# Delta scan on 32x32 tiles: the state stationary, 128-column movers, all gram steps ahead of the scan

### What is the reference?

```python
def step(S, inp):
    qt, kt, vt, at, bt = inp
    v_hat = jnp.einsum('bij,bi->bj', S, kt)
    err = vt - v_hat
    S = at[:, None, None] * S + bt[:, None, None] * (kt[:, :, None] * err[:, None, :])
    o = jnp.einsum('bij,bi->bj', S, qt)
    return (S, o)
S0 = jnp.zeros((BH, DK, DV), x.dtype)
_, O = lax.scan(step, S0, (Q, K, V, alpha, beta))
```

### What does the change do?

Three products of a group become two with 128 columns each. The state becomes the stationary operand, and one matmul of 64 columns per tile, row tile and chunk gives both the next sums and the outputs. DVE multiplies by the decays and then turns each 32x32 block. All 16 gram steps go ahead of the scan, the PE program has one part of preparation (and one part of the solve's application) per chunk, and the PSUM banks of the gram steps serve the scan later. The solve becomes a sequence of outer products in place. The lanes are loaded by four DMAs per step instead of one, the solved matrices by eight instead of one, straight into a tile that GpSimd cleared. The scaling by the write table moves to GpSimd for every step. The tile `q` and the tile `kv` become one tile `qkv`.

```diff
-    MATRICES = STEPS_OF_UNIT
-    EARLY = 10
+    QUADS = ROW_TILES
+    STEP_GROUPS = STEP // W
+    PAIRS_OF_SCAN = DELTA_GROUPS // 2
+    CHUNKS_OF_BLOCK = CHUNKS // BLOCKS
     FIRST_DVE_STEPS = 4
...
+    SOLVE_OPS = 2 + 2 * (C - 2)
+    SOLVE_AT_STEP = {7: 0, 8: 10, 9: 20}
+    EARLY_SOLVE = 14
+    WORK = (0, 1, 2, 3, 6, 7)
+    APPLY = (4, 5)
+    UW_RING = 3
+    STEP_RING = 4
+    PARTS_OF_PAIR = 4
+    PARTS_AHEAD = 5
+    HEADS_OF_PART = 2
+    T_LOADS = 2 * QUADS * 16
+    SPREAD_RING = 8
     solve_at = {}
...
-        gram = s.ps("gram", [P, ROW_TILES, BLK])
-        work = s.ps("work", [P, BANKS, BLK])
-        shared = s.ps("shared", [P, BLK])
...
+        banks = s.ps("banks", [P, 8, BLK])
...
+                    of_step = dram["delta_gram"][step].rearrange("a (g s) t -> (a g) s t", g=GROUPS_OF_BLOCK)
+                    for half in range(2):
+                        for h in range(2):
+                            at = half * W + h * C
+                            sp.dma_start(lanes[tokens(half * 2 + h, W), n % 2, z], of_step[:, half * C:(half + 1) * C, at:at + C]
+                                         ).then_inc(lanes_loaded[n % 2], 16)
...
+                def load_solved(n):
+                    sp.wait_ge(solve_stored, (n + 1) * 16)
+                    if n >= 2:
+                        sp.wait_ge(applied, UNIT_BLOCKS * (n - 1))
                     for step in range(n * STEPS_OF_UNIT, (n + 1) * STEPS_OF_UNIT):
-                        load_rows(step)
+                        of_lanes = dram["delta_solved"][step].rearrange("(k a g) (s t) -> k g s a t", k=2, g=GROUPS_OF_BLOCK, s=C)
+                        for g in range(GROUPS_OF_BLOCK):
+                            for half in range(2):
+                                sp.dma_start(spread[W * g + C * half:W * g + C * half + C, step % SPREAD_RING, :, C * half:C * half + C],
...
-                for step in range(4):
-                    load_tables(step)
+                load_tables(0)
+                load_tables(1)
...
+                for step in range(STEPS):
+                    if step + 2 < STEPS:
+                        load_tables(step + 2)
                     store_gram(step)
-                    load_tables(step + 4)
-                    if step >= 1:
+                    if 1 <= step <= 2 * STEPS_OF_UNIT:
                         load_lanes(step - 1)
-                load_lanes(7)
-                for step in (8, 9):
-                    store_gram(step)
...
+                def prepare_part(number):
+
+                    j, part = divmod(number, PARTS_OF_PAIR)
+                    w, tile = divmod(part, CT)
+                    i = 2 * j // GROUPS_OF_BLOCK
...
+                    for r in range(QUADS):
+                        to = slice(W * r, W * r + W)
+                        for place in range(2):
+                            g = (2 * j + place) % GROUPS_OF_BLOCK
+                            rows_of = slice(W * g, W * g + W)
+                            at = (w * CT + tile) * P
+                            mm = nc.tensor.matmul(banks[to, work(2 * j + place), at:at + P], uw[rows_of, i % UW_RING, w, tile * P + W * r:tile * P + W * r + W],
+                                                  movers[rows_of, i, :, :, tile, r], start=part == 0, stop=True, skip_group_check=True,
                                                   tile_position=(W * g, W * r))
-                    mm.then_inc(prepared_group, 1)
+                    if part == PARTS_OF_PAIR - 1:
+                        mm.then_inc(group_ready, 1)
...
                 def advance(chunk):
 
                     pe.wait_ge(state_ready, chunk + 1)
                     if half == 0:
                         pe.wait_ge(step_ready, group + 1)
-                    if chunk + 1 == CHUNKS:
-                        return
                     for tile in range(CT):
-                        at = 256 + tile * 64 + half * W
-                        for r in range(ROW_TILES):
+                        at = (CT + tile) * P + half * 2 * W
+                        for r in range(QUADS):
                             part = slice(W * r, W * r + W)
-                            mm = nc.tensor.matmul(work[part, group % BANKS, at:at + W], steps_of_state[part, group % BANKS, tile, half],
-                                                  state[part, chunk % 4, tile], start=False, stop=True, skip_group_check=True,
+                            mm = nc.tensor.matmul(banks[part, work(group), at:at + 2 * W], state[part, chunk % 2, tile],
+                                                  steps_of_state[part, group % STEP_RING, tile, half], start=False, stop=True, skip_group_check=True,
                                                   tile_position=(W * r, W * r))
                     mm.then_inc(sums_ready, 1)
 
-                def read(group):
-
-                    for half in range(2):
-                        for tile in range(CT):
-                            at = slice(384 + tile * 64, 384 + (tile + 1) * 64)
-                            for r in range(ROW_TILES):
-                                part = slice(W * r, W * r + W)
-                                to = work[part, group % BANKS, at].rearrange("p (h t) -> p h t", h=2)[:, :, half * C:(half + 1) * C]
-                                mm = nc.tensor.matmul(to, state[part, (2 * group + half) % 4, tile],
-                                                      steps_of_state[part, group % BANKS, tile, 2:4, half * C:(half + 1) * C],
-                                                      start=False, stop=True, skip_group_check=True, tile_position=(W * r, W * r))
-                    mm.then_inc(read_ready, 1)
-
                 for half in range(2):
-                    mm = nc.tensor.transpose(work[:, 0, tokens(half, P)], ratio_raw[:, tokens(half, P)], c["identity"][:])
+                    mm = nc.tensor.transpose(banks[:, QUADS, tokens(half, P)], ratio_raw[:, tokens(half, P)], c["identity"][:])
                 mm.then_inc(ratio_turned, 1)
-                for step in range(EARLY):
+                for step in range(STEPS):
+                    if step == 1:
+                        pe.wait_ge(ratio_ready, 2)
                     gram_of(step)
                     turn(step)
-                for tile in range(CT):
-                    apply_solved(0, tile)
-                pe.wait_ge(ratio_ready, 2)
-                for group in range(2):
-                    prepare(group)
-                for group in range(DELTA_GROUPS):
-                    i, g = divmod(group, GROUPS_OF_BLOCK)
-                    advance(2 * group)
-                    if group >= 1:
-                        read(group - 1)
-                    if g < 2 and i + 1 < BLOCKS:
-                        apply_solved(i + 1, g)
-                    if g >= 2 and i in STEPS_AT_BLOCK:
-                        gram_of(STEPS_AT_BLOCK[i][g - 2])
-                        turn(STEPS_AT_BLOCK[i][g - 2])
-                    advance(2 * group + 1)
-                    if group + 2 < DELTA_GROUPS:
-                        prepare(group + 2)
-                read(DELTA_GROUPS - 1)
+                pe.wait_ge(mix_ready, 2 * STEPS)
+                pe.wait_ge(rows_turned, STEPS)
+                for i in range(2):
+                    for k in range(CHUNKS_OF_BLOCK):
+                        apply_part(i, k)
+                for number in range(PARTS_AHEAD):
+                    prepare_part(number)
+                for chunk in range(CHUNKS):
+                    i, k = divmod(chunk, CHUNKS_OF_BLOCK)
+                    advance(chunk)
+                    if chunk + PARTS_AHEAD < PAIRS_OF_SCAN * PARTS_OF_PAIR:
+                        prepare_part(chunk + PARTS_AHEAD)
+                    if i + 2 < BLOCKS:
+                        apply_part(i + 2, k)
...
-                def copy_moving(step, heads):
...
+                def mask_step(step):
                     act.wait_ge(*scaled_at(step))
                     if step >= 2:
-
                         act.wait_ge(gram_ready, step - 1)
-                    for h in heads:
-                        for w, source in enumerate((kv[:, 0, step % 2], q[:, step % 2])):
-                            nc.scalar.activation(moving[:, step % 2, :, h, w], source[:, tokens(step // 2, STEP)].rearrange("p (a t) -> p a t", t=W),
-                                                 ACT.Copy, scale=parity[:, h:h + 1]).then_inc(moving_ready, 1)
+                    for h in range(2):
+                        nc.scalar.activation(moving[:, step % 2, :, :, h],
+                                             qkv[:, 0:2, step % 2, tokens(step // 2, STEP)].rearrange("p w (a t) -> p w a t", t=C),
+                                             ACT.Copy, scale=parity[:, h:h + 1]).then_inc(masked, 1)
 
                 def copy_gram(step):
 
-                    act.wait_ge(gram_ready, step + 1)
-                    if step >= 4:
```

(95 more changed lines are left out.)

380 lines of the change are left out of this document (163 added, 217 removed).

### Where does the old version spend its time?

How to read it: one execution, slowest core, us unless ns; L and a number is a source line. 1 busy time by engine, 2 the same in 40 slices (tenths; PEclk the granted TensorE clock), 3 DMA queues, 4 the chain that set the end, 5 groups by cost and what they waited for, 6 DMA issues and landing times. The chain is left out here.

```text
span 1328.2 us, 31863 instructions; the slowest of 8 cores (1302.3 to 1328.2 us)
## 1 busy us (share of the span) xinstructions
PE 999.3 (75%) x13868; PEld 508.7 (38%) x13868; DVE 663.1 (50%) x1232; ACT 570.9 (43%) x825; POOL 243.1 (18%) x227
## 2 busy tenths in 40 slices
PE   5789933238877777776858788899927999999555
PEld 2333412127766676674322223362202333333111
DVE  4435972354225133111554543587966777777223
ACT  4466774331422312112354753346813555555423
POOL 0000620323223112110000222254720000000003
PEclk9889865555555555555978899799957999999868
DMA  4014004450322302002101000100024444341220
GB/s 133 2 34 158 1 8 87 81 89 5 57 52 44 53 4 33 22 8 78 65 1 39 1 1 0 60 1 1 0 63 99 102 102 101 92 103 44 60 73 16
DMA packets 106723, 65.51 MB, mean 49 GB/s; under 512 B 75552, under 2 KB 91440, under 8 KB 105904
## 3 DMA queue, kind: packets, MB, share of 16 engines
q1 hardware_dynamic: 106064, 63.36, 19.8%
q0 software_dynamic: 512, 0.02, 0.0%
HBM read 29.89 MB, written 13.77 MB: 33 GB/s over the span
## 5 line engine op out<-in xcount | busy, mean ns | idle before, releaser
L1363 DVE TENSOR_REDUCE att_heads_maxima<-att_heads_peek 128x1 f32<-128x512 f32 x238 | 157.4, 688 | 70.5 <-PE att_heads_peek L1274 70.5
L1350 ACT ACTIVATE att_heads_probs<-att_heads_scores 128x1024 f32<-128x1024 f32 x128 | 130.6, 1024 | 135.2 <-PE att_heads_scores L1294 135.2
L1294 PE MATMUL att_heads_scores<-att_heads_q,att_heads_k 128*128 128x512 f16 (+1 forms) x512 | 153.0, 387 | 4.4 <-DVE att_heads_maxima L1363 3.2
L2304 DVE TENSOR_TENSOR delta_scan_state<-delta_scan_work,delta_scan_decays 128x64 f32<-128x64 f32 x127 | 28.4, 224 | 225.1 <-PE delta_scan_work L2056 224.8
L2156 ACT ACTIVATE delta_scan_halves<-delta_scan_work,delta_scan_parity 128x64 f32<-128x64 f32 x128 | 33.3, 311 | 221.7 <-PE delta_scan_work L2069 221.7
L1274 PE MATMUL att_heads_peek<-att_heads_k,att_heads_q 112*128 112x512 f16 x238 | 91.0, 386 | 25.3 <-DMA att_heads_k<-att_dot_k 25.2
L2037 PE MATMUL delta_scan_work<-delta_scan_uw,delta_scan_movers 32*32 32x32 f32 x2048 | 89.1, 240 | 8.3 <-issue 8.3
L2037 PEld LDWEIGHTS delta_scan_work<-delta_scan_uw,delta_scan_movers 32*32 32x32 f32 x2048 | 89.7, 145 | 11.5 <-issue 8.7
L2039 PE MATMUL delta_scan_work<-delta_scan_movers,delta_scan_uw 32*32 32x64 f32 x1024 | 88.6, 298 | 6.7 <-issue 6.7
L2030 PE MATMUL delta_scan_work<-delta_scan_movers,delta_scan_uw 32*32 32x128 f32 x1024 | 74.7, 412 | 16.0 <-ACT delta_scan_halves L2156 9.1
L1294 PEld LDWEIGHTS att_heads_scores<-att_heads_q,att_heads_k 128*128 128x128 f16 (+1 forms) x512 | 45.0, 99 | 101.3 <-ACT att_heads_probs L1350 52.6
(11 more groups left out here) (292 smaller groups left out, 1925.5 us busy)
## 6 DMA issues: line engine op xcount, KB each, us to landing
att_heads_k<-att_hel_k SPq DMA_DIRECT2D x96, 128.0 KB, 2.4
delta_scan_tables<-delta_tables SPq DMA_DIRECT2D x48, 128.0 KB
ffn_experts<-in_expert SPq DMA_DIRECT2D x2, 2056.0 KB
att_o<-att_heads_out_copy SPq DMA_DIRECT2D x16, 256.0 KB, 2.4
att_heads_q<-att_hel_q SPq DMA_DIRECT2D x96, 32.0 KB, 1.9
att_heads_k<-att_dot_k SPq DMA_DIRECT2D x48, 64.0 KB, 2.3
main_x<-in_x SPq DMA_DIRECT2D x4, 512.0 KB, 10.0
delta_kept_x<-main_x SPq DMA_DIRECT2D x1, 2048.0 KB, 8.4
```

The lines of the kernel that those rows point to most:

```text
L1294: mm = nc.tensor.matmul(scores[:, t % 2, j], k[0:rows, slot, number, tile * P:(tile + 1) * P], q[0:rows, slot, number], start=number == 1, ...
L1350: nc.scalar.activation(probs[:, t % PROBS], scores[:, t % 2], ACT.Exp, scale=LOGIT_SCALE).then_inc(probs_ready, 1)
L1363: nc.vector.tensor_reduce(maxima[:, tile, part:part + 1], peek_place(g), AX.X, ALU.max).then_inc(peek_read, 1)
```

### What were the times without the change?

| | |
|---|---|
| median of the runs | 1329.61 us |
| profiled execution, its own time | 1330.39 us |
| its span (slowest core) | 1328.2 us |
| spans of the eight cores | 1302.3 to 1328.2 us |
| granted TensorE clock, mean of a core | 0.762 to 0.780 |
| PE, DVE, ACT, POOL busy | 999.3, 663.1, 570.9, 243.1 us |
| instructions | 31863 |

### Faster or slower?

New time over old: 0.937, so faster.

The changed kernel takes 1248.37 us (median; 1245.62 to 1348.15) against 1329.44 us before: a ratio of 0.937, with a 95% interval from 0.929 to 0.946. It is 81 us faster. The 1348.15 us is one execution in which the cores of one die ran at a lower granted clock (0.705 to 0.723); medians here are of all four executions, ratios leave such an execution out.

A forecast was written before the change was run, and what follows sets the result against it. The prediction took PE to bound the scan and SyncE to pace the gram steps ahead of it. The scan was to shrink by 114 us and the front to grow from 95 to about 165 us: 44 us saved, 1286 us, range 1250 to 1330.

The forecast's parts named there:

- The forecast that PE bounds the scan: In the scan of the kernel before, PE was said to set the pace, busy for 247 of 322 us.
- The forecast's prices of a record: PE's scan matmuls after the change: preparation 72 us at 35 ns, state 61 us at 30 ns, application 34 us.
- the 114 us by which the scan was to shrink: Scan: predicted to take some 208 us, 1.6 us a chunk, which is 114 us less than before.
- the forecast's sum of 167 us: PE's work in the scan after the change: preparation 72 us, state 61 us and application 34 us.
- The forecast that PE's idle time stays at 7 ns a record, 41 us: Scan: the idle time before, 75 us over 10424 records or 7 ns each, was carried over, adding 41 us.
- the forecast's window: The stretch taken as the scan of the kernel before: 298 to 620 us, 322 us long.
- the 5888 records counted: PE's scan records expected after the change: 2048 of preparation, 2048 of the state and 1792 of application.
- The forecast that the chain through VectorE stays just below PE's pace: Scan: multiply and transpose were to stay just below 1.6 us a chunk, since preparation fills their gap.
- The forecast that SyncE's issuing paces the gram steps ahead of the scan: Ahead of the scan: lanes, gram store and three table loads, 0.46 + 1.56 + 6.38, some 8 us a step.
- The forecast that the part ahead of the scan grows by 70 us: Ahead of the scan: six more gram steps some 50 us, small DMAs 20 us; from 95 to about 165 us.
- The warning that each small DMA could cost SyncE 2 us: Rival ahead of the scan: growth of some 170 us instead of 70, 1385 us; slower by over 2% had chance 0.15.
- 44 forecast: Whole kernel: the predicted net saving of 44 us, giving 1286 us.

### Why the direction was right and the size wrong

**The main cause: the scan before was paced by the number of PE's matmul records, and the change cut them from 10299 to 5761.** (A record is one matmul or one pass of it; float32 leaves two.) The scan went from 319.0 to 185.4 us. Splitting each 128-column matmul of the preparation in two, with all columns unchanged, brought 1965 records and 57 us of scan back (1309.3 us in the profiled execution, against 1247.8 us); splitting the state's 64-column matmul brought 2026 records and 54 us (1311.5 us). Every other condition of the change stayed in these two runs.

| kernel | scan us | PE busy us | records | ns a record |
|---|---|---|---|---|
| before | 319.0 | 244.4 | 10299 | 31.0 |
| after | 185.4 | 161.0 | 5761 | 32.2 |
| preparation split in two | 242.6 | 174.6 | 7726 | 31.4 |
| state's matmul split in two | 239.8 | 173.2 | 7787 | 30.8 |
| one row group at a time | 191.9 | 182.5 | 5769 | 33.3 |
| application mostly left out | 175.0 | 136.8 | 4198 | 41.7 |

PE's busy time does not follow: with one row group at a time PE is busy for 8 us more than with the preparation split, and the scan is 51 us shorter.

**The changed kernel stands where this cause ends.** Its chain from state to state (the state's matmuls, VectorE's multiply and transpose) takes 1.27 us, where the kernel before needed 0.79 us. More than half of the periods (73 of 126) are at 1.27 us, 160 us for all, and the rest of the 185.4 us lies in longer ones. So in the changed kernel a record has no single price: an added one cost 27 to 29 ns, and leaving out 1563 of them saved 7 ns each. That its quotient, 32.2 ns, is so close to the one before is in part chance. A second transpose on the chain, 0.13 us a period, cost 4.8 us where a scan paced by the chain alone would have lost 16.

The Trainium skill's page "TensorE: Matmul & The Clock Gate", section "Wait — 56ns, not 53.3ns?", states that two matmuls never start less than about 25 ns apart, however few their columns. The traces do not show such a floor between records of different 32x32 tiles: with the preparation split in two, 27 records of 64 columns started within 0.38 us, about 15 ns apart. The 27 to 32 ns of the scans are means over such bursts and the stops between them.

Point by point:

- *The forecast that PE bounds the scan.* Right for the kernel before, and right in part after, where the chain is the pace in more than half of the chunks.
- *The forecast's prices of a record: 35 ns in preparation, because two row groups alternate where 73 ns was read with one row group at a time; 30 ns for the state, 19 ns for the application; 167 us in all.* This is the step that failed. Each price was the busy time of one group over its count, and the groups overlap one another, so it is no cost. The step from 73 to 35 ns, 78 us over 2048 records, was most of the 114 us by which the scan was to shrink. With the preparation put back to one row group at a time, its busy time rose from 60 to 85 ns a record, and the scan grew by 6.5 us, not by 78. What paid was the number of records. Read the same way, the three prices came out at 60, 43 and 51 ns, 296 us in sum for 161 us of busy time; that the forecast's sum of 167 us came near the 161 was luck.
- *The forecast that PE's idle time stays at 7 ns a record, 41 us.* It measured 24.4 us (185.4 less 161.0), and it is another kind of idle time: 13.6 us of it are waits for the state. With the 6 us of the sum above, and 3 us by which the forecast's window was longer, this is the miss of some 20 us in the scan. One price of the whole window before, 31 ns times the 5888 records counted, would have given 182 us; that this is close to 185 is luck too, as said.
- *The forecast that the chain through VectorE stays just below PE's pace.* Half right: its 1.27 us is below the mean of 1.47 us a chunk, but it is the pace in most chunks. With seven eighths of the application left out the scan fell to 175.0 us and no further.
- *The forecast that SyncE's issuing paces the gram steps ahead of the scan, some 8 us a step.* The spacing was right (7.8 us over the first ten steps), the reason was not. The three table loads of a step, priced at 6.4 us of SyncE's time, took 1.9 us for most steps after the change; and with one lanes DMA for four, which took 43 us of SyncE's issuing away, the steps were still 7.2 us apart and the kernel gained 12 us. GpSimd waits for the tables to land for 134.3 of the 160.5 us there; what their landing is limited by stays open.
- *The forecast that the part ahead of the scan grows by 70 us: 50 for six gram steps, 20 for small DMAs.* It grew by 56. From the eleventh step's store to the end of the last one took 36 us, 7.2 us a step, so the six steps cost 44 us. The way back of the first solved unit cost 19 us (26.4 us between two stores in place of 7.8), as its 32 loads, 15.5 us, stand ahead of the next table loads in SyncE's program. The 8 us that remain are time after the last of the stores: 18.7 us before, which held the first unit's solve and way back, and 11.0 us after. The forecast kept that time.
- *The warning that each small DMA could cost SyncE 2 us, for 1385 us.* It did not come about: the 32 loads took 0.48 us each.

The two misses, some 20 us in the scan and 14 us in the front, went the same way and add up with the rest of the kernel (4 us) to about the 37 us between 44 forecast and 81 measured. Of the records saved, about 400 belong to the six gram steps and their turns that left the scan. At 31 ns they are worth some 13 us there, and ahead of the scan the six steps cost 44 us. So that part alone looks like a loss of some 30 us inside a gain of 81. This is an estimate and was not tried. Nor was another order of SyncE's loads, in which the tables do not wait for the 32 loads.

What stays open: whether the 31 ns belong to the matmul, to the weight load that comes with every record, or to the supply of instructions; each record here has all three. With the preparation split in two, PE was idle for 68.0 of 242.6 us and 65 of these were put down to nothing that the profile shows, which points at the supply, but no run separates them.

### What carries over to other kernels?

Where a stage is made of many small matmuls on 32x32 tiles, price it as the length of the stretch over its records, and look for the form that has fewer, wider matmuls: up to 128 columns a split at the same columns cost 27 to 29 ns for each added record. Do not divide the busy time of one of several overlapping groups by its count. Before using such a price, read the shortest period of the chain in the trace: times the number of periods it is a floor, here 160 us, and the price ends well above it. Near the floor, at 185 us, fewer records bought 10 us more.

### What did the runs show of the hardware?

- The order of row groups matters little to these 32x32 tiles at 1.2 GHz: keeping to one row group instead of alternating two cost 6.5 us in 185, in one profile of each, for 2048 records of 128 columns.
- A record of 128 columns lasts 416 ns, one of 64 columns 308 ns and one of 32 columns 242 ns, and four scans with different mixes of them took 31 to 32 ns of the stream for each record. Splitting matmuls at the same columns (128 into 64, or 64 into 32) cost 29 and 27 ns for each added record.
- Records of different tiles start about 15 ns apart in a burst (27 in 0.38 us); the mean of 31 ns also holds stops of PE, such as one of 0.47 us.
- Two transposes of 128x64 values on VectorE that follow each other start 0.17 us apart though one lasts 0.24 us.
- The round from state to state (8 float32 matmuls of 64 columns with two records each, a multiply out of PSUM, a transpose of 128x64 values) takes 1.27 us with TensorE at 1.2 GHz.
- Loads in 64-byte runs cost less of the elapsed time than of the queue's: 12 lanes loads in one piece each, for 48 in small ones, took 43 us off SyncE's issuing and 12 us off the kernel.
